# Window attention with group normalisation on one core: the power in two halves, the moments merged, the last low parts on VectorE

## The chip, the cores and the metric

One core of one Trainium2 chip runs the whole program. The metric is the device time of one execution in microseconds; the profile's span (first to last instruction) is a little shorter than the time of the same execution. TensorE does the matrix products, VectorE (DVE in the rows), ScalarE (ACT) and GpSimd (POOL) the elementwise work, and SyncE (SP) and ScalarE issue the DMAs (SPq, ACTq).

## The reference, cut to what matters

```python
x = x + window_attention(group_norm(x))          # x: 8 images of 56 x 88 x 192, float32
# group_norm: 32 groups of 6 channels, mean and variance over one whole image and the group
#   (g - m) / sqrt(var + 1e-5)
# window_attention: windows of 7 x 11 = 77 tokens, 8 heads of 24
#   q, k, v = xw @ qkv_w + qkv_b ;  softmax(q k^T / sqrt(24)) v ;  out @ proj_w + proj_b
```

## The kernel before, in words

**Blocks and steps.** An image is cut into 4 blocks of 14 rows (two rows of windows, 16 windows each); 8 images give 32 blocks. A block is worked in 8 steps of two windows, so there are 256 steps. Every engine has its own hand-written loop over slots i (line 336 for GpSimd, 423 for ScalarE, 630 for VectorE, 748 for TensorE, 263 for SyncE), and in slot i it does one piece of each stage, each with its own lead or lag: step i's scores, row maxima (`neg_max`, L633) and exponentials (`probs`, L464), the output of step i-1, the division of step i-8 (`o32`, L340) and the output projection of step r = i-16 (`P_LAG`). A slot is thus one turn of a software pipeline, and its order on each engine is the order of the lines.

**High and low parts.** Products are made of float16 pairs. A high part is a copy (ScalarE, for the attention output L458, `oT_hi`), the low part is the difference of the float32 value and the high part (for the output L373, `oT_lo`, GpSimd). TensorE's projection (`project`, L715, called at L772) reads both, for a block of 8 steps at a time: at the first step of a block it waits for all 8 low parts (L770). `o32` has two buffers, so the division of a step may not overwrite what the low part of two steps earlier still reads.

**Projection and output.** Step r's projection goes into one PSUM bank, `ps_b`; only in the last block do odd steps go to `ps_q` (`y_bank`, L217), which is free by then. VectorE takes it out (L639) into the x ring, adding x. With one bank TensorE waits for VectorE before each step's projection (`dve_out`, L766). ScalarE's queue stores finished blocks (L382) and the last block in four pieces (L387).

**The softmax denominators** go by DMA: `den` out of `num` (L268), the reciprocal on VectorE (L653), to DRAM (L273) and back, spread over all partitions by four DMAs a step (`inv_all`, L280), all issued by SyncE. L340 multiplies by them.

**Statistics of the next image.** While image g-1 is worked on, VectorE gathers image g's statistics (L495) and, at the end of fixed slots counted back from image g's first step (the constants on line 88, `image_at`), turns them into mean and inverse deviation: 20 slots ahead the mean (L505, L506, after a TensorE product of ones, L682), 19 the deviations (L510, two instructions, one per half of the statistics), 18 their square (L515) and the second moments (L519, two instructions), 17 the variance (L526, L527). 16 slots ahead GpSimd raises the variance to the power -0.5 (`root`, L329 to L331: 112 partitions x 32 groups, one instruction) at the end of its slot, behind `oT_lo`. 15 and 14 slots ahead VectorE refines it by a Newton step (L535, L536, then L539, L540). GpSimd's normalisation (L352, L354) waits for `stats_done` (L348) 12 slots ahead. Seven images go this way (images 1 to 7 in what follows); image 0's statistics are made before the loop. In slots these are i = 32g-20 to 32g-14, so the power of image 7 stands at the end of slot 208.

Of the kernel before, what the change touches and what calls it, by code (L numbers as in the profile page):

```python
# [55 lines left out]
O_LAG = 8  # L56
P_LAG = PAIRS + O_LAG
FIRST, END = -NORM_LEAD, N_PAIRS + P_LAG
# [29 lines left out]
M1, DEV, SQ, DEV2, M2, ROOT, NEWTON, RSTD = 20, 19, 18, 18, 17, 16, 15, 14  # L88
# [7 lines left out]
def window_attention(nc, x, qkv_w, qkv_b, proj_w, proj_b, out):  # L96
# [4 lines left out]
    with ExitStack() as ctx:  # L101
# [63 lines left out]
        dve_inv, dve_out = sem("dve_inv"), sem("dve_out")  # L165
# [51 lines left out]
        def y_bank(r):  # L217
            return ps_q if r >= N_PAIRS - PAIRS and r % 2 else ps_b
# [75 lines left out]
        def _(pool):  # L294
# [34 lines left out]
            def root(g):  # L329
                pool.wait_ge(stat_var, g + 1)  # L330
                nc.gpsimd.tensor_tensor(st_root[:, :], st_var[:, :], half_power[:, :], ALU.pow).then_inc(pool_root, 1)  # L331
# [4 lines left out]
            for i in range(FIRST, END):  # L336
                o = i - O_LAG
                if exists(o):
                    pool.wait_ge(dma_inv_all[o % INV_BUFS], NG * 16 * (o // INV_BUFS + 1))
                    nc.gpsimd.tensor_tensor(o32[o % 2][:, :], num[o % NUM_BUFS][:, :], inv_all[o % INV_BUFS][:, :], ALU.mult)\  # L340
                        .then_inc(pool_o, 1)
# [29 lines left out]
                if exists(o):  # L371
# [4 lines left out]
                if g is not None:  # L376
                    root(g)
# [100 lines left out]
        def _(dve):  # L478
# [29 lines left out]
            def deviations(g):  # L508
                for h in range(2):
                    last = tt(st_dev[:, h, :, :], parts(g)[:, h, :, :, 1],  # L510
                              of_image(mean_all, g).unsqueeze(2).broadcast_to([PART, GROUPS, 2]), ALU.subtract)
                link(last)

            def square(g):
                link(tt(st_sq[:, :, :, :], st_dev[:, :, :, :], st_dev[:, :, :, :], ALU.mult))  # L515

            def second_moments(g):
                for h in range(2):
                    last = nc.vector.scalar_tensor_tensor(out=st_dev[:, h, :, :], in0=st_sq[:, h, :, :], scalar=float(N_PART),  # L519
                                                          in1=parts(g)[:, h, :, :, 2], op0=ALU.mult, op1=ALU.add)  # L520
                last.then_inc(stat_dev, 1)
# [7 lines left out]
            def newton_step(g):  # L529
                if g == 0:  # L530
                    dve.wait_ge(act_root, 1)
                else:
                    dve.wait_ge(pool_root, g)
# [96 lines left out]
            for i in range(FIRST, END):  # L630
# [5 lines left out]
                if exists(r):  # L636
# [4 lines left out]
                        scalar=out_scale[0:PART, :], in1=y, op0=ALU.mult, op1=ALU.add).then_inc(dve_out, 1)  # L641
                if exists(i):
# [33 lines left out]
        def _(pe):  # L676
# [71 lines left out]
            for i in range(FIRST, END):  # L748
# [16 lines left out]
                if exists(r):  # L765
                    reach(pe, dve_out, r if r <= N_PAIRS - PAIRS else r - 1)  # L766
# [86 lines left out]
```

## Time and profile before

| | before |
|---|---|
| median of 3 runs (lowest, highest) | 1455.03 us (1454.76, 1459.71) |
| the profiled execution's own time | 1452.75 us |
| its span | 1450.9 us |
| busy: PE / PEld / DVE / ACT / POOL | 91% / 81% / 72% / 68% / 71% |
| mean granted TensorE clock | 0.987 of full speed |
| the power, L331 | 7 instructions, 38.1 us |
| HBM read, written | 71.49 MB, 31.54 MB |

The busy shares are of the span. A granted clock of 1.00 is TensorE's 2.4 GHz and 0.50 is 1.2 GHz; a mean of 0.987 means that it was at the lower level for some 2.6% of the span. A slot takes about 5 us, a block of eight slots about 41 us.

### The profile page before, as it was taken

The numbers are of one execution on the slowest core, as the hardware profiler recorded it, in microseconds if no ns is written. First come the engines' busy times: TensorE is split into PE (matmuls) and PEld (weight loads), VectorE is DVE, ScalarE is ACT, GpSimd is POOL, SyncE is SP. The second block draws the span as 40 slices with busy tenths as digits, with TensorE's granted clock in tenths as the row PEclk, the third lists the DMA queues.
The fourth block names the chain that finished last, engine by engine and source line by source line (L and its number), as shares of the span: only waits on it lengthen the run. The fifth ranks groups of instructions, "written<-read, shape, count | busy, mean of one in ns | idle before, by whom it ended". The sixth has DMA issues, their size and how long they took to land.

```text
span 1450.9 us, 84355 instructions
## 1 busy us (share of the span) xinstructions
PE 1321.5 (91%) x36480; PEld 1174.7 (81%) x36480; DVE 1049.3 (72%) x2239; ACT 987.0 (68%) x1910; POOL 1027.8 (71%) x1786
## 2 busy tenths in 40 slices
PE   0288899999999999999999999999999999999995
PEld 0277788888888788888888888888888888888884
DVE  5777777777777777777777777777777776666762
ACT  0567677776777677776777767776777667777651
POOL 0547777778777887777777787778777777777433
PEclk9999999999999999999999999999999999999997
DMA  8412233433433334433444334433433322222234
GB/s 146 86 28 57 45 83 83 84 82 71 87 79 81 81 80 86 87 80 64 83 85 83 82 74 85 82 83 75 82 83 62 63 57 59 56 57 59 59 64 107
DMA packets 91236, 109.80 MB, mean 76 GB/s; under 512 B 50018, under 2 KB 83330, under 8 KB 83812
## 3 DMA queue, kind: packets, MB, share of 16 engines
q1 hardware_dynamic: 82996, 72.21, 22.8%
q10 hardware_dynamic: 7872, 32.18, 12.6%
q8 instruction: 291, 4.77, 1.4%
q14 instruction: 77, 0.63, 0.2%
HBM read 71.49 MB, written 31.54 MB: 71 GB/s over the span
## 4 chain that ended last, share of the span: by engine, by line
PE 77%; DVE 10%; POOL 4%; ACT 3%; issue 3%; DMA 2%; SPq 1%; ACTq 0%; POOLq 0%; DVEq 0%
PE ps_a L697 13%; PE ps_b L697 13%; PE ps_q L697 12%; PE ps_k L697 11%; PE ps_a L730 9%; PE ps_s L743 8%; PE ps_s L757 5%; DVE neg_max L633 3%; PE ps_q L793 3%; PE ps_k L826 3%; POOL st_root L331 3%; ACT probs L464 2%; DVE stat L495 2%; DMA x_ring<-in_x 1%; DVE q_hi L659 1%
## 5 line engine op out<-in xcount | busy, mean ns | idle before, releaser
L633 DVE TENSOR_REDUCE neg_max<-ps_s 77x16 bf16<-77x1232 f32 x256 | 369.6, 1444 | 158.1 <-PE ps_s L757 157.7
L373 POOL TENSOR_TENSOR oT_lo<-o,oT_hi 128x308 f16<-128x308 f32 x256 | 193.8, 757 | 266.3 <-ACT oT_hi L458 266.3
L464 ACT ACTIVATE probs<-ps_s,exp_shift,exp_scale 77x1232 f32<-77x1232 f32 x256 | 349.3, 1364 | 5.9 <-PE ps_s L743 4.5
L447 ACT ACTIVATE v_all<-ps_a 77x384 f32<-77x384 f32 x256 | 124.7, 487 | 192.4 <-PE ps_a L697 189.8
L313 POOL TENSOR_TENSOR x_split<-x_norm,x_split 112x128 f16<-112x128 f32 (+1 forms) x496 | 205.8, 436 | 67.1 <-ACT x_split L442 66.8
L697 PE MATMUL ps_a<-wv_hiA,xT 128*128 128x192 f16 x1024 | 213.2, 248 | 6.5 <-ACT num L428 3.4
L340 POOL TENSOR_TENSOR o<-num,inv_all 128x308 f32<-128x308 f32 x256 | 216.2, 845 | 2.9 <-DMA inv_all<-den_dram 2.9
L730 PE MATMUL ps_a<-probs,v_all 77*32 77x77 f32 x8192 | 194.6, 233 | 1.5 <-issue 1.4
L697 PE MATMUL ps_b<-wp_hi,oT_hi 128*112 128x192 f16 x694 | 184.1, 265 | 13.0 <-POOL oT_lo L373 7.5
L697 PE MATMUL ps_k<-xT,wqk_hiA 128*128 128x154 f16 x1024 | 191.4, 235 | 0.0
L648 DVE TENSOR_TENSOR k_lo<-ps_k,k_hi 128x308 f16<-128x308 f32 x256 | 123.1, 481 | 90.1 <-ACT k_hi L453 89.2
L697 PE MATMUL ps_q<-xT,wqk_hiA 128*128 128x154 f16 x1024 | 185.8, 235 | 0.1
L453 ACT ACTIVATE k_hi<-ps_k 128x308 f16<-128x308 f32 x256 | 110.1, 430 | 105.5 <-PE ps_k L697 105.5
L644 DVE TENSOR_TENSOR q_lo<-ps_q,q_hi 128x308 f16<-128x308 f32 x256 | 123.1, 481 | 80.1 <-PE ps_q L793 77.9
L354 POOL TENSOR_TENSOR x_norm<-x_norm,rstd_all 112x384 f32<-112x384 f32 (+1 forms) x248 | 162.1, 653 | 19.4
L697 PE MATMUL ps_b<-wp_hi,oT_lo 128*112 128x192 f16 x694 | 173.3, 250 | 0.1
L697 PE MATMUL ps_b<-wp_lo,oT_hi 128*112 128x192 f16 x694 | 173.2, 250 | 0.0
L434 ACT ACTIVATE xT<-ps_k 128x336 f16<-128x336 f16 x347 | 168.3, 524 | 5.3 <-PE ps_k L826 5.3
L730 PEld LDWEIGHTS ps_a<-probs,v_all 77*32 77x32 f32 x8192 | 146.1, 109 | 26.5 <-issue 2.5
L352 POOL TENSOR_TENSOR x_norm<-x_ring,mean_all 112x384 f32<-112x384 f32 (+1 forms) x248 | 161.5, 651 | 1.4 <-DVE x_split L613 1.4
L428 ACT ACTIVATE num<-ps_a 128x308 f32<-128x308 f32 x256 | 109.3, 427 | 68.8 <-PE ps_a L730 62.4
L458 ACT ACTIVATE oT_hi<-o 128x308 f16<-128x308 f32 x256 | 117.6, 459 | 27.7 <-POOL o L340 27.7
(147 smaller groups left out, 3757.5 us busy)
## 6 DMA issues: line engine op xcount, KB each, us to landing
inv_all<-den_dram SPq DMA_DIRECT2D x1024, 38.5 KB, 2.2
out<-x_ring ACTq DMA_DIRECT2D x248, 115.5 KB
x_ring<-in_x SPq DMA_DIRECT2D x240, 115.5 KB
den<-num SPq DMA_DIRECT2D x256, 4.8 KB
den_dram<-inv SPq DMA_DIRECT2D x256, 4.8 KB
x_ring<-in_x ACTq DMA_DIRECT2D x16, 115.5 KB
out<-x_ring ACTq DMA_DIRECT2D x1, 336.0 KB
out<-x_ring ACTq DMA_DIRECT2D x2, 168.0 KB
```

The costliest lines, as they stand in the source:

```text
L313: return nc.gpsimd.tensor_tensor(out, a, b, ALU.subtract)
L340: nc.gpsimd.tensor_tensor(o32[o % 2][:, :], num[o % NUM_BUFS][:, :], inv_all[o % INV_BUFS][:, :], ALU.mult)\
L352: nc.gpsimd.tensor_tensor(x4, raw, of_group(mean_all, g, tiles), ALU.subtract).then_inc(pool_centred, 1)
L354: nc.gpsimd.tensor_tensor(x4, x4, of_group(rstd_all, g, tiles), ALU.mult).then_inc(pool_norm, 1)
L373: nc.gpsimd.tensor_tensor(oT_tokens(oT_lo, o), by_column(o32[o % 2]), oT_tokens(oT_hi, o), ALU.subtract).then_inc(pool_oT, 1)
L434: last = nc.scalar.activation(xT_tokens(parity(x_s), t0 + c), xT_psum(x_bank(x_s), c), ACT.Copy)
L447: nc.scalar.activation(v_all[v % V_BUFS][:, :, 0:HD], ps_a[0:TOK, 0:2 * CH].rearrange("p (h d) -> p h d", d=HD), ACT.Copy)\
L464: nc.scalar.activation(probs[i % 2][:, :, :].rearrange("p g (a n) -> p g a n", a=4), scores(), ACT.Exp, bias=exp_shift[0:TOK, :], scale=ex ...
L633: nc.vector.tensor_reduce(neg_max[:, :, :, HD:HD + 1].rearrange("p a g e -> p g (a e)"), scores(), AXIS.X, ALU.max, negate=True).then_inc( ...
L644: tt(heads(q_lo), heads(ps_q), heads(q_hi), ALU.subtract).then_inc(dve_q, 1)
L697: last = mm(dst, lhsT, rhs, start=first and n == 0, stop=n == len(pairs) - 1, skip_group_check=True)
L730: last = mm(o, v_all[s % V_BUFS][:, HEADS * w + NG * j + g, :], probs[s % 2][:, g, at:at + TOK], start=True, stop=True, skip_group_check=True)
```

## The change

The power is made in two instructions of 16 groups each, the first at the end of slot 32g-16, the second at the end of slot 32g-15; the Newton steps move one slot later each, to 32g-14 and 32g-13. The deviations become one instruction, the factor `N_PART` moves from the second moments into the square, and the second moments become one addition. For the last four steps (252 to 255) the low part is made by VectorE, between L639 and L644 of its slot, on a new semaphore; GpSimd keeps only the division for them, and waits for VectorE's low part of two steps earlier. The projections of the last two blocks alternate between `ps_b` and `ps_q`, where it was the last block only.

```diff
+LAST = 4
-M1, DEV, SQ, DEV2, M2, ROOT, NEWTON, RSTD = 20, 19, 18, 18, 17, 16, 15, 14
+M1, DEV, SQ, DEV2, M2, ROOT, ROOT2, NEWTON, RSTD = 20, 19, 18, 18, 17, 16, 15, 14, 13
 def y_bank(r):
-    return ps_q if r >= N_PAIRS - PAIRS and r % 2 else ps_b
+    return ps_q if r >= N_PAIRS - 2 * PAIRS and r % 2 else ps_b
...
-def root(g):
+def root(g, half):
     pool.wait_ge(stat_var, g + 1)
-    nc.gpsimd.tensor_tensor(st_root[:, :], st_var[:, :], half_power[:, :], ALU.pow).then_inc(pool_root, 1)
+    at = slice(half * GROUPS // 2, (half + 1) * GROUPS // 2)
+    nc.gpsimd.tensor_tensor(st_root[:, at], st_var[:, at], half_power[:, at], ALU.pow).then_inc(pool_root, 1)
...
     pool.wait_ge(dma_inv_all[o % INV_BUFS], NG * 16 * (o // INV_BUFS + 1))
+    if o == N_PAIRS - LAST + 1:
+        pool.wait_ge(pool_oT, N_PAIRS - LAST)
+    reach(pool, dve_oT, o - 1 - (N_PAIRS - LAST))
     nc.gpsimd.tensor_tensor(o32[o % 2][:, :], num[o % NUM_BUFS][:, :], inv_all[o % INV_BUFS][:, :], ALU.mult)
...
-if exists(o):
+if exists(o, N_PAIRS - LAST):
     pool.wait_ge(act_oT, o + 1)
     nc.gpsimd.tensor_tensor(oT_tokens(oT_lo, o), by_column(o32[o % 2]), oT_tokens(oT_hi, o),
                             ALU.subtract).then_inc(pool_oT, 1)
 g = image_at(i, ROOT)
 if g is not None:
-    root(g)
+    root(g, 0)
+g = image_at(i, ROOT2)
+if g is not None:
+    root(g, 1)
...
 def deviations(g):
-    for h in range(2):
-        last = tt(st_dev[:, h, :, :], parts(g)[:, h, :, :, 1],
-                  of_image(mean_all, g).unsqueeze(2).broadcast_to([PART, GROUPS, 2]), ALU.subtract)
-    link(last)
+    link(tt(st_dev[:, :, :, :], parts(g)[:, :, :, :, 1],
+            of_image(mean_all, g).unsqueeze(1).unsqueeze(3).broadcast_to([PART, 2, GROUPS, 2]), ALU.subtract))
 def square(g):
-    link(tt(st_sq[:, :, :, :], st_dev[:, :, :, :], st_dev[:, :, :, :], ALU.mult))
+    link(nc.vector.scalar_tensor_tensor(out=st_sq[:, :, :, :], in0=st_dev[:, :, :, :], scalar=float(N_PART),
+                                        in1=st_dev[:, :, :, :], op0=ALU.mult, op1=ALU.mult))
 def second_moments(g):
-    for h in range(2):
-        last = nc.vector.scalar_tensor_tensor(out=st_dev[:, h, :, :], in0=st_sq[:, h, :, :], scalar=float(N_PART),
-                                              in1=parts(g)[:, h, :, :, 2], op0=ALU.mult, op1=ALU.add)
-    last.then_inc(stat_dev, 1)
+    tt(st_dev[:, :, :, :], st_sq[:, :, :, :], parts(g)[:, :, :, :, 2], ALU.add).then_inc(stat_dev, 1)
-        dve.wait_ge(pool_root, g)
+        dve.wait_ge(pool_root, 2 * g)
...
+o = i - O_LAG
+if N_PAIRS - LAST <= o < N_PAIRS:
+    dve.wait_ge(act_oT, o + 1)
+    tt(oT_tokens(oT_lo, o), by_column(o32[o % 2]), oT_tokens(oT_hi, o), ALU.subtract).then_inc(dve_oT, 1)
...
-reach(pe, dve_out, r if r <= N_PAIRS - PAIRS else r - 1)
-if r == N_PAIRS - PAIRS + 1:
+reach(pe, dve_out, r if r <= N_PAIRS - 2 * PAIRS else r - 1)
+if r == N_PAIRS - 2 * PAIRS + 1:
     pe.wait_ge(dve_q, N_PAIRS)
 if r % PAIRS == 0:
-    pe.wait_ge(pool_oT, r + PAIRS)
+    pe.wait_ge(pool_oT, min(r + PAIRS, N_PAIRS - LAST))
+if r == N_PAIRS - PAIRS:
+    pe.wait_ge(dve_oT, LAST)
```

## Rows read from the trace of the kernel before

**Rows 1.** The page: the chain that ended last, share of the span by line.

```profile
PE ps_a L697 13%; PE ps_b L697 13%; PE ps_q L697 12%; PE ps_k L697 11%; PE ps_a L730 9%; PE ps_s L743 8%; PE ps_s L757 5%; DVE neg_max L633 3%; PE ps_q L793 3%; PE ps_k L826 3%; POOL st_root L331 3%; ACT probs L464 2%; DVE stat L495 2%; DMA x_ring<-in_x 1%; DVE q_hi L659 1%
```

**Rows 2.** VectorE's timeline, row maxima alone (start, length, what; in brackets idle before).

```profile
155.89 1.44 DVE L633 TENSOR_REDUCE neg_max<-ps_s 77x16 bf16<-77x1232 f32 x1 [0.35 <-PE ps_s L757]
...
180.67 1.44 DVE L633 TENSOR_REDUCE neg_max<-ps_s 77x16 bf16<-77x1232 f32 x1 [0.66 <-PE ps_s L757]
...
1168.39 1.44 DVE L633 TENSOR_REDUCE neg_max<-ps_s 77x16 bf16<-77x1232 f32 x1 [0.35 <-PE ps_s L757]
...
1173.74 1.44 DVE L633 TENSOR_REDUCE neg_max<-ps_s 77x16 bf16<-77x1232 f32 x1 [0.76 <-PE ps_s L757]
...
1181.29 1.45 DVE L633 TENSOR_REDUCE neg_max<-ps_s 77x16 bf16<-77x1232 f32 x1 [1.81 <-PE ps_s L757]
...
1193.26 1.45 DVE L633 TENSOR_REDUCE neg_max<-ps_s 77x16 bf16<-77x1232 f32 x1 [0.73 <-PE ps_s L757]
...
1295.49 1.45 DVE L633 TENSOR_REDUCE neg_max<-ps_s 77x16 bf16<-77x1232 f32 x1 [0.76 <-PE ps_s L757]
...
1316.32 1.45 DVE L633 TENSOR_REDUCE neg_max<-ps_s 77x16 bf16<-77x1232 f32 x1 [0.73 <-PE ps_s L757]
```

**Rows 3.** GpSimd's timeline around the power of image 7.

```profile
1172.72 5.43 POOL L331 TENSOR_TENSOR st_root<-st_var,half_power 112x32 f32<-112x32 f32 x1
1178.11 0.83 POOL L340 TENSOR_TENSOR o<-num,inv_all 128x308 f32<-128x308 f32 x1
1178.91 0.52 POOL L352 TENSOR_TENSOR x_norm<-x_ring,mean_all 112x192 f32<-112x192 f32 x1
...
1180.96 0.77 POOL L373 TENSOR_TENSOR oT_lo<-o,oT_hi 128x308 f16<-128x308 f32 x1
```

**Rows 4.** ScalarE's timeline in slot 209, and TensorE's at the start of slot 210.

```profile
1176.51 0.43 ACT L453 ACTIVATE k_hi<-ps_k 128x308 f16<-128x308 f32 x1 [0.34 <-PE ps_k L697]
...
1180.85 0.32 PE L757 MATMUL ps_s<-k_hi,q_hi 25*128 25x77 f16 x16 [2.21 <-ACT probs L464]
```

**Rows 5.** Stretches behind image 3's and image 7's power (last columns: clock, DMA, GB/s).

```profile
506.00:513.00 7.00, 5.58 (x162) 5.05 (x163) 4.47 (x9) 4.99 (x9) 6.55 (x14) 1.00 0.38 74
1182.00:1188.00 6.00, 5.93 (x137) 5.34 (x135) 3.49 (x7) 2.73 (x5) 3.92 (x8) 0.72 0.18 26
```

**Rows 6.** Timelines of VectorE, GpSimd and TensorE around image 7's moments.

```profile
1156.38 1.61 DVE L510 TENSOR_TENSOR st_dev<-stat,mean_all 112x64 f32<-112x64 f32 x2
1158.03 1.44 DVE L633 TENSOR_REDUCE neg_max<-ps_s 77x16 bf16<-77x1232 f32 x1
...
1162.85 0.62 DVE L519 SCALAR_TENSOR_TENSOR st_dev<-st_sq,stat 112x64 f32<-112x64 f32 x2
...
1156.23 0.85 POOL L340 TENSOR_TENSOR o<-num,inv_all 128x308 f32<-128x308 f32 x1
1157.04 0.87 POOL L352 TENSOR_TENSOR x_norm<-x_ring,mean_all 112x384 f32<-112x384 f32 x1
...
1156.82 0.39 PE L757 MATMUL ps_s<-k_hi,q_hi 25*128 25x77 f16 x16
```

**Rows 7.** By tile, all instructions of a line: ns min/median/max, first and last start.

```profile
L510 DVE TENSOR_TENSOR st_dev<-stat,mean_all x16: 223/788/899, 42.3 to 1157.1; 112x64 f32<-112x64 f32 x16
...
L331 POOL TENSOR_TENSOR st_root<-st_var,half_power x7: 5428/5428/5486, 160.2 to 1172.7; 112x32 f32<-112x32 f32 x7
```

**Rows 8.** The end: GpSimd and TensorE in time; the inv_all DMAs from 1430.

```profile
1434.20 0.83 POOL L340 TENSOR_TENSOR o<-num,inv_all 128x308 f32<-128x308 f32 x1
...
1436.49 0.38 PE L697 MATMUL ps_b<-wp_hi,oT_hi 128*112 128x192 f16 x1 [7.48 <-POOL oT_lo L373]
...
L280 SPq DMA_DIRECT2D inv_all<-den_dram x5: 366/422/422, 1429.7 to 1431.6; - x5
...
DMA to landing us min/median/max: 1.9/1.9/1.9
```

**Rows 9.** The groups by line: VectorE's low part of k (count, busy, mean ns).

```profile
L648 DVE TENSOR_TENSOR k_lo<-ps_k,k_hi 128x308 f16<-128x308 f32 x256 | 123.1, 481 | 90.1 <-ACT k_hi L453 89.2 <-issue 1.0
```

More of the change, by code:

```diff
@@ L164, in window_attention @@
         dve_max, dve_q_hi, dve_q, dve_k = sem("dve_max"), sem("dve_q_hi"), sem("dve_q"), sem("dve_k")
-        dve_inv, dve_out = sem("dve_inv"), sem("dve_out")
+        dve_inv, dve_out, dve_oT = sem("dve_inv"), sem("dve_out"), sem("dve_oT")
         pool_o, pool_oT, pool_x = sem("pool_o"), sem("pool_oT"), sem("pool_x")
```

## The prediction

> **What bounds the kernel now.** I read the chain that ended last first: some three quarters of it are TensorE's lines, and the one GpSimd line on it is the power, L331, with 3% of the span from seven instructions [rows 1]. So TensorE sets the pace of a slot, and the power breaks in. Next I read the row maxima, one per slot, as a clock of the pipeline: from one start to the next is one slot. Four slots without image work take 1316.32 - 1295.49 = 20.83 us. The four slots 208 to 211, which start with the slot that ends in image 7's power, take 1193.26 - 1168.39 = 24.87, 4.04 more; image 1's take 180.67 - 155.89 = 24.78, 3.95 more [rows 2]. Over the seven images the same reading gives 26.5 us, of which 0.6 in image 6 lie ahead of its power. That is 25.9 us to be won at most.
>
> What are the 4 us? GpSimd is in the power for 5.43 us [rows 3]. ScalarE copies `k_hi` at 1176.51, and would be ready for `oT_hi` of slot 209 at about 1176.9 [rows 4]; but that needs the division L340, which ends only at 1178.94 [rows 3]. The exponentials stand behind `oT_hi` on ScalarE, the next scores wait for them, and TensorE sits idle for 2.21 us [rows 4]. So lateness of L340 goes to TensorE one for one. Slot 209 takes 7.55 us (1173.74 to 1181.29) [rows 2], where a slot of its kind takes 5.3. The two slots after it take another 11.97 [rows 2], 1.8 more than normal, and there TensorE's granted clock is 0.72 over six us, which is the 1.2 GHz level for some 3.4 us; it had stood idle just before. Behind image 3's power the clock stays at 1.00, so the fall does not follow every such wait [rows 5].
>
> **The power in two halves.** The trace has only one size of it, 32 groups in 5.43 us, seven times almost alike [rows 7]. Bounds for a half: 2.72 if all of it goes with the groups, 5.43 if none does. The nearest rows are GpSimd's own instructions of two sizes: L352 takes 0.52 for 192 elements [rows 3] and 0.87 for 384 [rows 6], so 0.17 is fixed. I take (5.43 - 0.17) / 2 + 0.17 = 2.80 us.
>
> Step through image 7 with it. The first half starts at 1172.72 and L340 at 1175.5, so its division ends at 1176.35, before ScalarE asks at 1176.9: the first slot loses nothing. From L340 to `oT_lo` GpSimd needs 1180.96 - 1178.11 = 2.85, and `oT_lo` 0.73 more [rows 3], so the second half runs from 1179.1 to 1181.9 and slot 210's division ends at 1182.7. ScalarE asks one slot of 5.3 later than before, at 1182.2. **Lateness 0.5 to 0.6**, I take 0.55. After it the same 2.85 us of work leave GpSimd back in time in slot 211. I count no clock fall for a wait this short.
>
> The Newton steps: the first now comes at the end of slot 210, when the second half has ended 1.7 us before it, and its two operations lie under the 0.55. The second comes at the end of slot 211 and is followed by GpSimd's wait for it in slot 212 (L348). What is queued behind that wait on GpSimd is the normalisation L352 and L354, the split and this slot's `oT_lo`; it holds them by about 0.5, and the slot's idle time takes that up. On VectorE I count 0.2 for the next maximum (0 if all is hidden, 0.75 if it goes like the deviations below).
>
> After: 0.55 + 0.2 = 0.75 an image, 5.2 in all. **Gain 25.9 - 5.2 = 20.7 us.**
>
> **The moments.** The two deviations take 1.61 us for 64 elements each [rows 6], where one alone took 0.22 at the least [rows 7]. GpSimd's L340 ends at 1157.08 and its L352 at 1157.91; each deviation ends within 0.1 of one of them [rows 6]. So an operation of VectorE with both inputs in SBUF waits for the GpSimd instruction then running, and the price is one wait per instruction, not per element. One merged instruction would wait for L340 and end at about 1157.25. The scores of that slot were done by 1156.82 + 0.39 = 1157.21, and the maximum began only at 1158.03 [rows 6]: gain 0.75. The Trainium skill gives this rule too (SBUF — State Buffer, the single rule on the shared port pair); the trace agrees, with 0.79 against 0.22. The square costs as much as before. The two second moments took 0.62 together [rows 6], the first behind a GpSimd instruction; the merged addition saves the second's share, between 0.1 and 0.3, I take 0.15. **0.9 an image, seven times: 6.2 us** (bounds 0 and 7.5). Image 0's setup gains 0.1.
>
> **The end.** In the last steps GpSimd alternates division, wait for ScalarE, low part. The last division starts at 1434.20, and TensorE starts the last block at 1436.49, having waited 7.48 us for the low part [rows 8]. With VectorE making the low parts the next thing late is the data: the last `inv_all` DMA is issued at 1431.6 and lands 1.9 later, at 1433.5 [rows 8]. SyncE's queue issues these DMAs back to back and nothing in the change is ahead of them there. So the last division gains 0.7. Its low part, on VectorE with GpSimd idle by then, costs about what VectorE's low part of k costs, 0.48 [rows 9], against 0.74 to 0.77 on GpSimd [rows 3]: 0.3 more. **1.0 us** (bounds -1 and 2). Queued behind VectorE's new waits are L639 of steps 245 to 248; TensorE's projection of 247 needs 245's, of 248 needs 246's, and both come before the last low part. The rule of the port pair speaks against moving this operation, as it has both inputs in SBUF: each of the first three could wait for one division of 0.83, but the last, which counts, finds GpSimd idle. The second bank for steps 240 to 247 saves waits of TensorE ahead of those 7.48 us of idleness: 0.
>
> **Sum.** 20.7 + 6.2 + 0.1 + 1.0 = 28.0 us, of the profiled execution: span 1450.9 to 1422.9, its own time 1452.75 to 1424.75. The median of the runs stands 2.3 above that execution, so I forecast 1427.0.
>
> **The rivals.**
>
> *A, the power has a fixed price.* If most of the 5.43 us is paid per instruction, two instructions pay it twice. For it: seven equal durations [rows 7], and no second size in the trace. Against: GpSimd's other instructions have 0.17 fixed, and 32 groups of a power would be a plausible 0.16 us each. With a half of h GpSimd is late by 0.55 + 2 (h - 2.8) in all, since it catches up nowhere between the two. If all is fixed, h is 5.43 and that is 5.8, with 0.2 behind it 6.0 against 3.7 now: 16 us more over seven images, less 7.3 for the rest, 1464; and if both halves bring the clock fall of 1.8, 25 more, 1489. I put it at 1477. It decides from h = 4.3, where 3.55 + 0.2 is all that the power costs now, and from h = 4.8 the gain of the moments is gone too. The Trainium skill (GPSIMD Engine Reference, Instruction dispatch) says that the first call of freshly loaded code pays about 6 us unseen in the profile, and otherwise tens of cycles per instruction. If the power's code were fetched for each call, this rival would hold; no run here shows it yet.
>
> *B, a part is fixed,* about 1 us: half 3.2, slot 210 late by 1.4. That costs 0.8 an image, 6 in all, and with a clock fall in some of them 6 more: 1433 to 1439.
>
> *C, the short wait still brings the clock down.* Each image then loses another 1.6 to 1.8: 1439. For it: five of the seven images show a fall now. Against: they had 2.2 us of idleness, and image 3 with as much shows none [rows 5].
>
> *D, the merged moments gain nothing,* because the merged instruction is passed by GpSimd's next one and waits for both: 1433.
>
> *E, the end gets worse.* VectorE's waits hold its other work and the last block starts a microsecond late: 1429. Alone it changes no verdict.
>
> **Chances.** The forecast 0.68; A 0.06; B 0.09; C 0.07; D 0.07; E 0.03. A measurement of this kernel can tell about 0.5%, 7 us, from no change. All but A give faster by more than that, and of A half or more: faster 0.94, same 0.02, slower 0.04. The range reaches down by what my counts of lateness could be too large (0.75 an image, 5 us) and a little of the moments: 1420. Upwards it takes in B, C and D: 1440.
>
> **What would show it.** L331 14 times at 2.8 us, in place of 7 at 5.43; the row maxima of slots 208 to 212 at 5.35, 5.35, 5.9 and 5.0; TensorE's wait for the exponentials down from 2.2 to under 0.7 in those slots; clock 1.00 throughout the loop and only the end at the low level; L510 eight times at 0.8, no longer 16; the last division starting as its DMA lands; the last block's first product 1.0 us sooner, counted from the last row maximum. It would be wrong if L331's mean is above 3.3, if the clock still falls behind the powers, or if the maxima of slots 204 to 208 keep their distance.

## The result: 4 us faster, where 28 were forecast

| | before | after |
|---|---|---|
| median (lowest, highest), runs | 1454.76 us (1452.29, 1462.16), 19 | 1450.46 us (1442.65, 1456.16), 19 |
| ratio after/before, 95% | | 0.9967 [0.9952, 0.9981] |
| profiled execution, its span | 1452.75, 1450.9 us | 1455.08, 1453.3 us |
| mean granted clock | 0.987 | 0.984 |

The forecast of 1427.0 and the whole range of 1420 to 1440 were missed. The change gains some 4 us in the median, and less than the 0.5% that a measurement can tell with comfort. The runs of after spread with the clock, from 1442.65 to 1452.57 us at a mean of 0.990 and 0.991 to 1453.3 to 1456.2 at 0.983 to 0.985, and the profiled execution is at the slow end, so I compare stretches of it, not its span.

**The instructions did what the prediction said of them, but for one.** All instructions of a line, after the change (duration in ns, minimum/median/maximum; first and last start):

```profile
L333 POOL TENSOR_TENSOR st_root<-st_var,half_power x14: 2892/2900/2958, 159.3 to 1179.8; 112x16 f32<-112x16 f32 x14
L539 DVE TENSOR_TENSOR newton<-st_root x8: 192/3206/3293, 47.6 to 1184.2; 112x32 f32<-112x32 f32 x8
L517 DVE TENSOR_TENSOR st_dev<-stat,mean_all x8: 518/846/854, 42.3 to 1157.7; 112x128 f32<-112x128 f32 x8
L521 DVE SCALAR_TENSOR_TENSOR st_sq<-st_dev x8: 845/850/949, 42.8 to 1162.6; 112x128 f32<-112x128 f32 x8
L525 DVE TENSOR_TENSOR st_dev<-st_sq,stat x8: 535/542/557, 43.8 to 1163.5; 112x128 f32<-112x128 f32 x8
```

Half a power takes 2.90 us where I had 2.80. The deviations, one instruction now, take 0.85 in place of two that took up to 1.61 together [rows 6]. But the first operation of the Newton step, L539, takes 3.21 us, seven times: 0.19 is what it needs (its minimum, in image 0's setup, when GpSimd is idle). GpSimd's timeline around it, image 7:

```profile
1179.77 2.90 POOL L333 TENSOR_TENSOR st_root<-st_var,half_power 112x16 f32<-112x16 f32 x1
1182.64 0.83 POOL L345 TENSOR_TENSOR o<-num,inv_all 128x308 f32<-128x308 f32 x1
1183.43 0.52 POOL L357 TENSOR_TENSOR x_norm<-x_ring,mean_all 112x192 f32<-112x192 f32 x1
1184.04 0.52 POOL L359 TENSOR_TENSOR x_norm<-x_norm,rstd_all 112x192 f32<-112x192 f32 x1
1184.52 0.69 POOL L314 TENSOR_TENSOR x_split<-x_norm,x_split 112x64 f16<-112x64 f32 x2
1185.15 0.30 POOL L375 COPY xT<-xT 64x112 f16<-64x112 f16 x1
1185.39 0.76 POOL L378 TENSOR_TENSOR oT_lo<-o,oT_hi 128x308 f16<-128x308 f32 x1
1186.12 0.83 POOL L345 TENSOR_TENSOR o<-num,inv_all 128x308 f32<-128x308 f32 x1
1186.91 0.51 POOL L357 TENSOR_TENSOR x_norm<-x_ring,mean_all 112x192 f32<-112x192 f32 x1
1187.50 0.58 POOL L359 TENSOR_TENSOR x_norm<-x_norm,rstd_all 112x192 f32<-112x192 f32 x1
```

VectorE in the same stretch, and TensorE's two waits behind it:

```profile
1184.18 3.29 DVE L539 TENSOR_TENSOR newton<-st_root 112x32 f32<-112x32 f32 x1
1187.51 0.19 DVE L540 TENSOR_TENSOR newton<-newton,st_var 112x32 f32<-112x32 f32 x1
1187.73 1.45 DVE L637 TENSOR_REDUCE neg_max<-ps_s 77x16 bf16<-77x1232 f32 x1
```

```profile
1185.38 0.32 PE L765 MATMUL ps_s<-k_hi,q_hi 25*128 25x77 f16 x16 [0.80 <-ACT probs L472]
...
1189.23 0.31 PE L803 MATMUL ps_q<-ident_aug,neg_max 77*128 77x77 bf16 x4 [1.73 <-DVE neg_max L637]
```

L539 arrives at 1184.18, within GpSimd's L359, and ends at 1187.47. After that GpSimd goes through five more rows that touch or overlap, from the split L314 to L357, and the hold ends 0.05 after the last of them, L357 at 1187.42, where GpSimd pauses for 0.08 us: L359 waits on a semaphore for L357. The scores were there at about 1185.7 (1185.38 + 0.32), and the row maximum begins only at 1187.73. So TensorE now waits twice in that slot: 0.80 for the exponentials, as foreseen (0.55), and 1.73 for the maximum, which nobody had foreseen. Then the clock falls:

```profile
1188.00:1192.00 4.00, 2.77 (x70) 2.47 (x70) 2.78 (x6) 2.04 (x3) 2.19 (x6) 0.79 0.29 39
1192.00:1198.00 6.00, 6.00 (x124) 5.38 (x126) 2.90 (x6) 1.86 (x5) 2.94 (x6) 0.57 0.18 50
```

In the column of the clock stand 0.79 and 0.57; before it was 0.72 over six us at this place [rows 5]. Over the loop the lower level lasts 6.8 us behind the powers of four images; before it lasted 3.4 behind four and 6.8 behind one. The row maxima show the sum (times of start, slots 208 to 212):

```profile
1169.01 1.44 DVE L637 TENSOR_REDUCE neg_max<-ps_s 77x16 bf16<-77x1232 f32 x1 [0.35 <-PE ps_s L765]
1174.35 1.44 DVE L637 TENSOR_REDUCE neg_max<-ps_s 77x16 bf16<-77x1232 f32 x1 [0.76 <-PE ps_s L765]
1179.67 1.45 DVE L637 TENSOR_REDUCE neg_max<-ps_s 77x16 bf16<-77x1232 f32 x1 [0.72 <-PE ps_s L765]
...
1193.76 1.44 DVE L637 TENSOR_REDUCE neg_max<-ps_s 77x16 bf16<-77x1232 f32 x1 [1.07 <-PE ps_s L765]
```

Slots 208 and 209 take 5.34 and 5.32, as forecast (5.35 each; before, slot 209 took 7.55 [rows 2]). Slot 210 takes 1187.73 - 1179.67 = 8.06, not 5.9. The four together take 24.75, against 24.87 before: **the stall of the power is gone, and a hold of VectorE as long has come one slot later.**

The end gained nothing:

```profile
1436.19 0.83 POOL L345 TENSOR_TENSOR o<-num,inv_all 128x308 f32<-128x308 f32 x1 [1.19 <-DMA inv_all<-den_dram]
```

```profile
1438.18 0.38 PE L705 MATMUL ps_b<-wp_hi,oT_hi 128*112 128x192 f16 x1 [5.79 <-DVE oT_lo L649]
```

The last division starts as its DMA lands, as forecast. But that DMA comes later than forecast: the last division starts 22.0 us behind the last row maximum, 21.3 before, and from that maximum to the end it takes 39.1 us, against 38.1 before.

For the experiments I use a ledger from the row maxima, summed over the seven images: slots 32g-20 to 32g-17 ("moments") and the eight from 32g-16 ("power"). For comparison: the eight slots from 32g on, which have neither moments nor a power, take 40.7 to 41.3 us in before, 286.8 over the seven images.

| | moments | power | last maximum to end |
|---|---|---|---|
| before | 150.6 | 310.0 | 38.1 |
| after | 145.9 | 315.0 | 39.1 |

### The profile page after: what moved, and what is told of

It is laid out like the page before. It is cut to its first block, busy times and chain, and to the rows that moved or that the text cites. A ratio compares the mean times of both kernels' runs of the same rounds, so it can differ in the third digit from the quotient of the medians.

```text
span 1453.3 us, 84349 instructions
## 1 busy us (share of the span) xinstructions
PE 1325.1 (91%) x36480; PEld 1178.3 (81%) x36480; DVE 1057.5 (73%) x2227; ACT 987.4 (68%) x1910; POOL 1026.8 (71%) x1789
## 4 chain that ended last, share of the span: by engine, by line
PE 81%; DVE 9%; ACT 3%; issue 3%; DMA 2%; POOL 1%; SPq 1%; ACTq 0%; POOLq 0%; DVEq 0%
PE ps_a L705 14%; PE ps_b L705 13%; PE ps_q L705 13%; PE ps_k L705 12%; PE ps_a L738 10%; PE ps_s L751 9%; PE ps_s L765 5%; PE ps_k L836 3%; PE ps_q L803 3%; DVE neg_max L637 3%; DMA x_ring<-in_x 2%; DVE newton L539 2%; ACT probs L472 1%; DVE stat L503 1%; DVE q_hi L667 1%
## 5 line engine op out<-in xcount | busy, mean ns | idle before, releaser
L378 POOL TENSOR_TENSOR oT_lo<-o,oT_hi 128x308 f16<-128x308 f32 x252 | 190.7, 757 | 261.3 <-ACT oT_hi L466 260.7
L314 POOL TENSOR_TENSOR x_split<-x_norm,x_split 112x128 f16<-112x128 f32 (+1 forms) x496 | 205.7, 436 | 66.4 <-ACT x_split L450 66.2
L345 POOL TENSOR_TENSOR o<-num,inv_all 128x308 f32<-128x308 f32 x256 | 216.2, 845 | 7.4 <-DMA inv_all<-den_dram 7.4
L738 PE MATMUL ps_a<-probs,v_all 77*32 77x77 f32 x8192 | 198.1, 234 | 1.2 <-issue 0.7
L705 PE MATMUL ps_b<-wp_hi,oT_hi 128*112 128x192 f16 x684 | 181.0, 265 | 10.5 <-DVE oT_lo L649 5.8
L359 POOL TENSOR_TENSOR x_norm<-x_norm,rstd_all 112x384 f32<-112x384 f32 (+1 forms) x248 | 161.9, 653 | 19.4
L705 PE MATMUL ps_b<-wp_lo,oT_hi 128*112 128x192 f16 x684 | 170.2, 249 | 0.0
L705 PE MATMUL ps_b<-wp_hi,oT_lo 128*112 128x192 f16 x684 | 170.1, 249 | 0.0
L357 POOL TENSOR_TENSOR x_norm<-x_ring,mean_all 112x384 f32<-112x384 f32 (+1 forms) x248 | 162.0, 653 | 4.2 <-DVE rstd_all L544 2.8
L667 DVE CAST q_hi<-ps_q 128x308 f16<-128x308 f32 x256 | 119.2, 466 | 23.9 <-PE ps_q L705 23.3
```

The lines of the kernel that those rows point to most:

```text
L314: return nc.gpsimd.tensor_tensor(out, a, b, ALU.subtract)
L357: nc.gpsimd.tensor_tensor(x4, raw, of_group(mean_all, g, tiles), ALU.subtract).then_inc(pool_centred, 1)
L359: nc.gpsimd.tensor_tensor(x4, x4, of_group(rstd_all, g, tiles), ALU.mult).then_inc(pool_norm, 1)
L378: nc.gpsimd.tensor_tensor(oT_tokens(oT_lo, o), by_column(o32[o % 2]), oT_tokens(oT_hi, o), ALU.subtract).then_inc(pool_oT, 1)
L667: copy(heads(q_hi), heads(ps_q)).then_inc(dve_q_hi, 1)
L705: last = mm(dst, lhsT, rhs, start=first and n == 0, stop=n == len(pairs) - 1, skip_group_check=True)
```

## The experiments

**1. Both Newton steps one slot later,** at the end of the slot ahead of the one in which GpSimd waits for them.

```diff
-... ROOT, ROOT2, NEWTON, RSTD = 20, 19, 18, 18, 17, 16, 15, 14, 13
+... ROOT, ROOT2, NEWTON, RSTD = 20, 19, 18, 18, 17, 16, 15, 13, 13
```

> The change with one thing moved: the first Newton step goes from the end of slot 32g-14 to the end of slot 32g-13, where the second already is. Theory Q (the multiplication L539 lands in a stretch in which GpSimd runs one instruction behind the other, is held for 3.2 us until that stretch has its first pause, and this is what stops TensorE by 1.7 us and brings its clock down): in slot 32g-13 GpSimd has caught up and stands waiting for the Newton steps, so L539 lasts under 0.9, slot 210 takes 5.9 to 6.1 in place of 8.06, TensorE's clock stays at 1.00 through the loop, and the time is 1424 to 1434. Rival H (the two halves themselves, with their 0.8 us wait of TensorE for the exponentials, bring the clock down and cost the time, and the Newton step only coincides): the clock still falls behind most powers, and the time is above 1440.

Measured: 1431.91 us (1429.62 to 1433.63), ratio 0.9820 [0.9798, 0.9843]. The ledger has 145.6, 292.4 and 38.8; image 7's slots take 5.35, 5.32, 6.06 and 5.30. The Newton step (all instructions of the line, then the clock behind image 7's power):

```profile
L539 DVE TENSOR_TENSOR newton<-st_root x8: 193/631/703, 48.3 to 1173.3; 112x32 f32<-112x32 f32 x8
```

```profile
1173.00:1179.00 6.00, 5.68 (x178) 4.83 (x181) 4.90 (x11) 4.21 (x9) 4.94 (x9) 1.00 0.31 65
1179.00:1185.00 6.00, 5.64 (x163) 5.15 (x164) 3.97 (x7) 4.92 (x10) 5.58 (x10) 1.00 0.19 43
```

The hold is 0.63, over one instruction: L539 arrives in a division, and GpSimd's next instruction has to wait for the Newton steps themselves. The clock stays at 1.00 through the whole loop. One number in the source is worth 18.5 us against after by the medians (21 by the two ratios). The place of the Newton step is the cause of most of the shortfall.

**2 to 4. One part of the change at a time,** each added to the kernel before: the power in halves with the Newton steps moved as in the change; the moments; the tail (low parts on VectorE, two banks).

```diff
 # 2: root(g, half) in slots 32g-16 and 32g-15, NEWTON 14, RSTD 13; nothing else
 # 3: deviations, square, second_moments of after; nothing else
 # 4: LAST = 4, dve_oT, y_bank of after; nothing else
```

> The kernel before with only the power in two halves and the Newton steps one slot later. Theory Q: the whole gain of this part is eaten by the held multiplication: L539 3.2 us seven times, falls of the clock behind most powers, time 1453 to 1459 against 1454.5 before. Rival T (the halves gain, and the end of the kernel loses it again): under 1440.

> The kernel before with only the moments in three operations. Both theories: the deviations save one wait for a GpSimd instruction (slots 204 to 208 from 21.5 to 20.6 us), 6 us over seven images, 1447 to 1450. If a rival is right that an earlier start of the power only moves the waiting, it is 1454.

> The kernel before with only the end changed: the last four low parts on VectorE and the last two blocks in two banks. Theory Q: worth between -1 and +1 us, 1453 to 1456, since the last inv_all DMA then sets the last division. Rival T (the end gives back what the power gains): 3 us or more slower than before.

| | median, us | ratio | moments, power |
|---|---|---|---|
| 2, power | 1456.38 | 0.9995 [0.9971, 1.0020] | 151.8, 310.8 |
| 3, moments | 1451.28 | 0.9957 [0.9935, 0.9979] | 145.4, 311.7 |
| 4, tail | 1457.07 | 0.9996 [0.9977, 1.0016] | 150.6, 309.4 |

What after gains comes from the moments: 5.2 us by the ledger of experiment 3, 4.7 in after (6.2 forecast). The halves alone gain nothing, with the same L539 of 3.21 us; the tail gains nothing either (last maximum to end 37.9).

**5. One pause for GpSimd.** The Newton steps stay where the change has them. GpSimd gets one wait, on its own semaphore, for its own last instruction, ahead of the split of slot 32g-14.

```diff
+                    if image_at(i, NEWTON) is not None:
+                        pool.wait_ge(pool_norm, n - PAIRS + 1)
                     xs = x_step(x_split, x_s)
```

> The changed kernel with one wait more on GpSimd, in slot 32g-14 alone: ahead of the split it waits for its own normalisation to be complete, a pause of some 0.1 us in the stretch that it otherwise runs without one. Theory Q (the held multiplication is let in at a pause of GpSimd, and only there): L539 gets in at that pause and lasts 0.4 to 0.7 in place of 3.2, slot 210 takes under 6.5, and the time is 1428 to 1440. Rival F (it is let in by turn or by which instruction runs, and a pause makes no difference, or the pause is not what matters between L357 and L359): L539 stays at 3 us or more, and the time stays at 1448 to 1457.

Measured: 1433.01 us (1432.37 to 1433.68), ratio 0.9831 [0.9817, 0.9844]; ledger 146.1, 291.4.

```profile
L541 DVE TENSOR_TENSOR newton<-st_root x8: 193/332/412, 48.1 to 1164.8; 112x32 f32<-112x32 f32 x8
```

Same slot, same operation, same load on GpSimd, and the hold is 0.33 in place of 3.21. The wait that lets VectorE in costs nothing that the ledger shows. So it was neither the operation nor the slot as such, but that GpSimd went from one instruction to the next without a pause.

**6. The first Newton step through PSUM,** so that no operation of it has two inputs in SBUF. It takes three operations in place of two.

```diff
-link(tt(newton[:, :], st_root[:, :], st_root[:, :], ALU.mult))
-link(tt(newton[:, :], newton[:, :], st_var[:, :], ALU.mult))
+link(copy(square_ps, st_root[:, :]))                       # square_ps: a spare piece of ps_q
+link(tt(square_ps, square_ps, st_root[:, :], ALU.mult))
+link(tt(newton[:, :], square_ps, st_var[:, :], ALU.mult))
```

> The changed kernel with the first Newton step, in its place at the end of slot 32g-14, made of operations with at most one input in SBUF: the root is copied into a free part of a PSUM bank, squared there against the SBUF copy, and multiplied by the variance, three operations in place of two. GpSimd's stretch without a pause stays as it is. Theory Q (what is held is an operation with two inputs in SBUF): none of the three lasts over 0.4, slot 210 takes 5.9 to 6.3, the time is 1428 to 1440. Rival W (any VectorE write or read of SBUF is held by the stretch, or the hold comes from the semaphore of the root): the first of them lasts about 3 us, and the time stays near 1450.

Measured: 1432.53 us (1432.03 to 1434.78), ratio 0.9830 [0.9816, 0.9844]; ledger 146.8, 292.5.

```profile
L544 DVE COPY ps_q<-st_root x7: 173/177/185, 171.8 to 1167.9; 112x32 f32<-112x32 f32 x7
L545 DVE TENSOR_TENSOR ps_q<-ps_q,st_root x7: 199/199/200, 172.0 to 1168.1; 112x32 f32<-112x32 f32 x7
L546 DVE TENSOR_TENSOR newton<-ps_q,st_var x7: 191/191/191, 172.2 to 1168.4; 112x32 f32<-112x32 f32 x7
```

None is held (image 0 keeps the old form), in the slot in which L539 stood for 3.2 us. It takes both: two inputs in SBUF on VectorE, and an unbroken chain on GpSimd. The Trainium skill has the first half (SBUF — State Buffer, Who interferes with whom, and the summary for kernel authors): an operation of VectorE with both inputs in SBUF contends with GpSimd's reads, and the one that comes second blocks until the first has finished. The trace agrees on who contends, but the skill's measure, one instruction, is short by five rows of GpSimd here.

**7. The power in quarters,** 8 groups each ahead of `oT_lo` in slots 32g-16 to 32g-13, both Newton steps in 32g-13.

```diff
+for quarter in range(QUARTERS):
+    g = image_at(i, ROOT - quarter)
+    if g is not None:
+        root(g, quarter)
 if exists(o, N_PAIRS - LAST):
     pool.wait_ge(act_oT, o + 1)
```

> The changed kernel with the power in four pieces of 8 groups, in slots 32g-16 to 32g-13, ahead of oT_lo, where GpSimd stands waiting for ScalarE, and both Newton steps at the end of slot 32g-13. From 5.43 for 32 groups and 2.90 for 16 a piece of 8 should take 1.63 us. Theory Q with the halves' lateness as the rest of the cost: no slot is late by more than 0.3, slots 208 to 210 take 5.35, 5.3, 5.3 to 5.5, the clock stays up in the loop, and the time is 1420 to 1428, under that of the kernel with the late Newton step (1432). If that lateness costs nothing it is 1432.

**8. The halves two slots apart,** in 32g-16 and 32g-14, both Newton steps in 32g-13.

```diff
-... ROOT, ROOT2, NEWTON, RSTD = 20, 19, 18, 18, 17, 16, 15, 14, 13
+... ROOT, ROOT2, NEWTON, RSTD = 20, 19, 18, 18, 17, 16, 14, 13, 13
```

> The changed kernel with the halves two slots apart (32g-16 and 32g-14) and both Newton steps at the end of slot 32g-13. Each half alone leaves the division of the next slot in time (ending about 0.4 before ScalarE asks, and after the second, in a shorter slot, about 0.1 late). Theory Q: slot 210 takes 5.35, slot 211 4.9 to 5.4, time 1422 to 1430. If the halves cost by themselves wherever they stand, it is that of the kernel with the late Newton step, 1432.

The quarters: 1429.06 us (1422.63 to 1430.37), ratio 0.9808 [0.9794, 0.9822], ledger 145.1, 288.3; that is 1 us above the range I expected. The spaced halves: 1438.76 us (1436.44 to 1440.60), ratio 0.9869 [0.9853, 0.9885], ledger 145.7, 299.6, 9 us above the range, and behind image 1's power the clock falls as well. The lines of 7, and then the same Newton operation in 8:

```profile
L334 POOL TENSOR_TENSOR st_root<-st_var,half_power x28: 1627/1630/1689, 158.5 to 1160.3; 112x8 f32<-112x8 f32 x28
L538 DVE TENSOR_TENSOR newton<-st_root x8: 193/906/1179, 48.9 to 1162.3; 112x32 f32<-112x32 f32 x8
```

```profile
L539 DVE TENSOR_TENSOR newton<-st_root x8: 191/2169/2248, 47.2 to 1175.6; 112x32 f32<-112x32 f32 x8
```

A quarter costs 1.63 us, so the power is 0.16 us a group and about 0.36 for each instruction: (5.43 - 1.63) / 24 and 1.63 - 8 x 0.158; it gives 2.90 for a half. In 8 every slot is punctual at first (5.35, 5.36, 5.33), and then one takes 6.85: the second half stands directly ahead of the Newton step and has left GpSimd behind again, so L539 is held over L314, L375, L378 and L345 until GpSimd has to wait for the step itself. Where the power stands matters less than where GpSimd is when VectorE asks.

**9. A map of the holds.** To the kernel before, in each of the slots 20 to 235, one product of 112 x 32 elements on VectorE, both inputs in SBUF, its result unused, at six places of the slot in turn.

```diff
+def look(i, place):
+    if 20 <= i < 236 and (i * 5 + i // 8) % 6 == place:
+        tt(probe[:, :], probe_in[:, :], probe_in[:, :], ALU.mult)
```

> The kernel before with one small multiplication more on VectorE in nearly every slot (two inputs in SBUF, 112x32, result unused), at six places of the slot in turn, so that it arrives in front of and within every kind of GpSimd instruction. It measures what holds such an operation. Theory Q (let in only where GpSimd pauses: before L354, which waits for L352, and where it waits for another engine): a multiplication that arrives in an idle GpSimd takes 0.2; one that arrives in L313, L370 ahead of an idle stretch is let in at the end of L370; one that arrives in L373 is held over L340 and L352 as well, 1.5 to 2.2 us. Rival I (one wait for the instruction then running, as the prediction had it): none above 0.95, the one that arrives in L373 ends with L373. The kernel's own time rises by the held ones and is of no interest.

The 216 products take 0.17 to 0.75 us. Those that find GpSimd idle (47) take 0.17 or 0.18. One that arrives in `oT_lo` is held to 0.05 after its end, though the division follows at once (VectorE, then GpSimd):

```profile
781.19 0.56 DVE L635 TENSOR_TENSOR probe<-probe_in 112x32 f32<-112x32 f32 x1
```

```profile
780.95 0.75 POOL L375 TENSOR_TENSOR oT_lo<-o,oT_hi 128x308 f16<-128x308 f32 x1 [0.62 <-ACT oT_hi L460]
781.66 0.84 POOL L342 TENSOR_TENSOR o<-num,inv_all 128x308 f32<-128x308 f32 x1
```

36 products look like this one, and none is held over a second instruction. My theory, that only a pause lets VectorE in, falls as it was worded: **with a punctual GpSimd one instruction is the rule**, which is what rows 6 had shown and what I had built on. And four products that arrived in a running power took 0.18, so the power itself holds nobody:

```profile
1019.44 0.18 DVE L635 TENSOR_TENSOR probe<-probe_in 112x32 f32<-112x32 f32 x1
```

```profile
1016.33 5.42 POOL L333 TENSOR_TENSOR st_root<-st_var,half_power 112x32 f32<-112x32 f32 x1
```

The same run has the long hold too, in the kernel's own Newton step. The products push L537 and L538 later, and in two images of seven L538 arrives as L356 starts, just behind GpSimd's pause and with GpSimd late after the power (VectorE, then GpSimd):

```profile
338.59 3.54 DVE L538 TENSOR_TENSOR newton<-newton,st_var 112x32 f32<-112x32 f32 x1
```

```profile
338.58 0.52 POOL L356 TENSOR_TENSOR x_norm<-x_norm,rstd_all 112x192 f32<-112x192 f32 x1
```

It is held over the same six rows as L539 in after, though VectorE itself wrote its input. But the two operations just ahead of it met the same late GpSimd and were held for one instruction each: the product in the division, 0.67, and L537 in L354, 0.56. Nor was the Newton step of before, which also arrived in the division behind the power, held for longer, though L352 touches that division [rows 3]:

```profile
1178.24 0.75 DVE L535 TENSOR_TENSOR newton<-st_root 112x32 f32<-112x32 f32 x1
```

Every long hold so far has a GpSimd that is behind; not every operation that meets one is held for long.

**10 and 11. Versions without the holds.** 10 is 7 with both Newton steps through PSUM; 11 also takes mean, deviations, square and second moments through PSUM.

```diff
+link(tt(dev_ps, parts(g)[:, :, :, :, 1], mean_ps..., ALU.subtract))       # 11: dev_ps, mean_ps in ps_q
+link(copy(st_dev[:, :, :, :], dev_ps))
+link(nc.vector.scalar_tensor_tensor(out=dev_ps, in0=dev_ps, scalar=float(N_PART),
+                                    in1=st_dev[:, :, :, :], op0=ALU.mult, op1=ALU.mult))
+tt(st_dev[:, :, :, :], dev_ps, parts(g)[:, :, :, :, 2], ALU.add).then_inc(stat_dev, 1)
```

> The kernel with four pieces, with both Newton steps through PSUM, so that no operation of theirs has two inputs in SBUF (one operation more). Theory Q: the 1.18 us for which the first multiplication is held at the end of slot 32g-13 goes, about 0.7 us an image, and the time is 3 to 6 us under that of the four pieces (1429). If the rest of that slot's length is GpSimd's lateness, it stays at 1429.

> As the one before, and the mean, the deviations, their square and the second moments too go through PSUM, again with no operation of two inputs in SBUF (two operations more an image). Theory Q: slots 32g-20 to 32g-17 go from 20.7 to about 20.0 us, 4 to 5 us over seven images: 1418 to 1424. If what is left in those slots is TensorE's own work for the statistics, nothing is gained on the one before.

10: 1428.47 us (1427.45 to 1430.61), ratio 0.9808 [0.9791, 0.9825], ledger 145.8, 286.9. 11: **1421.60 us** (1419.51 to 1426.51), ratio 0.9760 [0.9739, 0.9782], ledger 142.4, 286.8. The moments in 11, all eight images:

```profile
L524 DVE COPY st_dev<-ps_q x8: 280/280/293, 42.2 to 1134.6; 112x128 f32<-112x128 f32 x8
L525 DVE SCALAR_TENSOR_TENSOR ps_q<-ps_q,st_dev x8: 299/300/300, 42.5 to 1134.9; 112x128 f32<-112x128 f32 x8
L529 DVE TENSOR_TENSOR st_dev<-ps_q,stat x8: 320/327/331, 42.9 to 1135.2; 112x128 f32<-112x128 f32 x8
```

10 is no faster than 7 (3 to 6 us less were expected): without the hold of 0.9 us slots 32g-16 to 32g-13 are 3.1 us shorter over the seven images, and the four slots behind them are 1.7 longer. The power's ledger is at the 286.8 of eight slots without a power, so nothing of the power is left to win there. In 11 the square needs 0.30 in place of 0.85, the second moments 0.33 in place of 0.54. The 0.85 of L521, before and after, was mostly a hold too. 11 is the fastest version, 29 us under after by the medians; the ledger of its moments accounts for 3.4 of the 6.9 us between 10 and 11.

**12. The map again, with GpSimd behind.** Kernel 1, and in two blocks of each image a spare power of 16 groups (result unused) at the end of slots 0 and 1 of the block, and the product of experiment 9 in slots 1, 2 and 3.

```diff
+if in_backlog(i, 0, 1):
+    nc.gpsimd.tensor_tensor(spare[i % 2][:, :], probe_in[:, 0:GROUPS // 2], half_power[:, 0:GROUPS // 2], ALU.pow)
...
+if in_backlog(i, 1, 3) and (i + i // 8) % 6 == place:
+    tt(probe[i % 8 % 4][:, :], probe_in[:, :], probe_in[:, :], ALU.mult)
```

> The kernel after with both Newton steps in slot 32g-13 (as in the first experiment), and beside it, in two of the four blocks of every image, which have no image's statistics on GpSimd: a power of 16 spare groups at the end of the first and of the second slot of the block on GpSimd, and one unused product of 112 x 32 elements with both inputs in SBUF on VectorE in each of the slots 1, 2 and 3 of the block, in turn at six places of the slot. The spare powers leave GpSimd late by some 0.6 to 3 us until it catches up in slot 3. This is the map of the ninth experiment taken again with GpSimd behind. Theory B (while GpSimd is behind, its instructions follow each other with no wait still to be met, and an operation of VectorE that arrives in one of them is held until GpSimd's next real pause): of the products that arrive in an instruction of GpSimd other than the power, a good part takes 1.2 us and more, over two to seven instructions. The rival (a hold lasts for one instruction, and the 3.2 us of the first Newton operation come of something about that operation, its input just written by the power for one): none of the products takes over 0.9 us, as in the ninth experiment. In neither does a product that arrives in a running power take over 0.2 us. The time is about 14 blocks x 1 to 4 us above the first experiment, 1445 to 1490, which is not what the run is for.

All 42 products, then one of them with VectorE's next instruction, then GpSimd beside it:

```profile
L645 DVE TENSOR_TENSOR probe<-probe_in x42: 181/689/2867, 209.4 to 1274.7; 112x32 f32<-112x32 f32 x42
```

```profile
215.85 2.85 DVE L645 TENSOR_TENSOR probe<-probe_in 112x32 f32<-112x32 f32 x1
218.63 1.43 DVE L650 TENSOR_REDUCE neg_max<-ps_s 77x16 bf16<-77x1232 f32 x1
```

```profile
211.00 2.89 POOL L393 TENSOR_TENSOR spare<-probe_in,half_power 112x16 f32<-112x16 f32 x1
...
215.75 0.69 POOL L320 TENSOR_TENSOR x_split<-x_norm,x_split 112x64 f16<-112x64 f32 x2
216.38 0.30 POOL L381 COPY xT<-xT 64x112 f16<-64x112 f16 x1
216.62 0.76 POOL L384 TENSOR_TENSOR oT_lo<-o,oT_hi 128x308 f16<-128x308 f32 x1
217.34 0.83 POOL L351 TENSOR_TENSOR o<-num,inv_all 128x308 f32<-128x308 f32 x1
218.14 0.51 POOL L363 TENSOR_TENSOR x_norm<-x_ring,mean_all 112x192 f32<-112x192 f32 x1
218.73 0.53 POOL L365 TENSOR_TENSOR x_norm<-x_norm,rstd_all 112x192 f32<-112x192 f32 x1
```

The product arrives in the split, is held over the copy, the low part, the division and the centring, and ends at 218.70, 0.05 after L363 and inside the pause of 0.08 ahead of L365. Seven products of 42 look like this (2.66 to 2.87), six more take 1.39 to 1.41 over two instructions, and one 1.18, also over two. None of the 216 of experiment 9 took over 0.75. Nothing here was just written by the power, and no statistics are involved: **the long hold belongs to a GpSimd that is behind.** The rival, which had everything under 0.9, falls. My statement is not the whole rule either: in the slot after the first spare power GpSimd is behind too, but seven products are held over the two instructions of the split alone (0.62) and seven over the division alone (0.76 to 0.84), and only after the second power do they wait for GpSimd's pause. In slot 3 all 14 take 0.18 or 0.19. And in every run it is a power that puts GpSimd behind; a lateness that comes of something else was not tried. The six of 1.4 us arrive in the last 0.06 us of a power, so a power that is about to hand over to the next instruction does not let VectorE in first. One run, 1455.36 us; its time was not the question.

## Why the prediction was wrong

**The step that failed: "The Newton steps".** It said that the first one comes at the end of slot 210, when the second half has ended 1.7 us before it, and that "its two operations lie under the 0.55". Place and time were right: the half ends at 1182.67 (1179.77 + 2.90) and L539 starts at 1184.18. The price was not. I had read off rows 6 that an operation of VectorE with both inputs in SBUF waits "for the GpSimd instruction then running", and took that for the whole rule. Rows 6 show a GpSimd that is on time; the Newton step of before meets a late one, and happened to be held for one instruction too (L535, 0.75). The change puts the operation behind a half power, in the one stretch in which GpSimd is late and runs seven instructions in a row; there it waits for the chain, 3.21 us. The prediction had GpSimd late at this place, and it had the two engines at odds; it did not put the two together. Shown by experiments 1, 5, 6 (each removes one condition and is 17 to 19 us faster than after) and 12 (both conditions made afresh, and the hold is back). What else decides between one instruction and the whole chain stays open.

**What of the rest held,** counted in experiments 1 to 4 and 6, in which the hold is absent or a part stands alone:

- *The power in halves: gain 20.7.* The mechanism was right: slots 208 and 209 take what was forecast. By the prediction's own reading, four slots from 32g-16 against 20.83, before has 26.5 us too much over the seven images, experiment 1 has 9.2 and experiment 6, where nothing of the first Newton step is held, 6.0. That is 1.3 and 0.86 an image, where 0.75 was forecast. A part of the difference is the half, 2.90 where I took 2.80 (0.36 fixed, not 0.17): by the prediction's own 0.55 + 2 (h - 2.8) the lateness is then 0.75, and TensorE waits 0.80 in after. In experiment 1 the first Newton operation is held for 0.63 besides. The ledger of eight slots gains less, 310.0 - 292.4 = 17.6 in experiment 1 and 17.5 in experiment 6; in 6 the four slots behind take 3.0 more than in before, and why is open.
- *The moments: gain 6.2.* 5.2 in experiment 3, 4.7 in after (seven times 0.9 would be 6.3, a slip of no weight). One instruction is held once; that a merged one passes and waits twice (rival D) did not happen. That the square "costs as much as before" was right and hid something: it was being held all along.
- *The end: gain 1.0.* None. I had the last DMA land at 1433.5 whatever GpSimd does, 0.7 ahead of the last division. With the tail alone (experiment 4) the division waits for its DMA four times running, up to 2.34 us, and the last one starts 21.4 us behind the last row maximum, as before (1434.20 - 1412.88 = 21.3); in after it is 22.0. So the data sets the time, and it comes later than I had it. In all three traces SyncE issues without a pause from the last `den` on; its last issue ends 19.1 us behind the last row maximum in before, 19.8 in experiment 4 and 20.4 in after. What lengthens the issuing was not tried. Of rival E the mechanism is there: in experiment 4 TensorE waits 4.54 us for L643, which stands on VectorE behind the new low part; but TensorE has 4.4 more to wait after it, and it costs nothing.
- *"I count no clock fall for a wait this short"* held: in experiments 1, 5 and 6 TensorE waits some 0.8 us in slot 210 and the loop's clock stays at 1.00. With 0.80 and 1.73 in one slot it falls, behind four images of seven. Rival C is out, and the clock's share of the shortfall came through the hold.
- *Rivals A and B:* the power is nearly all per group. Out.

The sum without the failed step: 17.6 + 5.2 + 0 = 22.8 of the 28.0 forecast; experiment 1 gives 24.7 in the medians and 19.1 in the spans. The hold then took 18.5 of it back (1450.46 - 1431.91): 1.7 to 2.5 us in slot 32g-14 of each image (8.06 against 6.06 in image 7), and in the four images whose clock falls another 2.1 to 2.6 in the slots that follow.

The result lay outside every rival for the same reason. None of the five had VectorE held over more than two instructions of GpSimd (that was D, at the moments), though the change moved an operation that can be held next to the latest stretch of GpSimd. The price of that case was in no row of before, and should have been bounded by the chain, not by one instruction: up to 3 us an image.

## What to carry to other kernels

When an operation of VectorE with two inputs in SBUF is moved, look where GpSimd is when it arrives: on time, it costs the rest of one GpSimd instruction; behind, it can cost the whole chain up to GpSimd's next pause. Put such operations where GpSimd is about to wait (experiment 1), give GpSimd a wait that costs nothing (5), or take one input from PSUM (6). Just behind a wait is no good place: there the long holds of after and of experiment 9 began. And when a long instruction is cut in pieces, ask what its lateness used to shield: what comes into the first slot after it inherits it.

## What the runs showed of the hardware that I had not expected

- An operation that needs 0.19 us was held for 3.21 us until the sixth row of GpSimd had ended, and let in within 0.05 us of a pause of 0.08 us (after; again in experiment 12, 2.85 us over five rows, and in experiment 9, 3.54 over six). One wait of GpSimd on its own semaphore brings it to 0.33 (experiment 5).
- The same kind of operation is held over one instruction only, 0.75 at the most in 216, when GpSimd is on time (experiment 9), though its instructions touch there as well. With a GpSimd that is behind both occur: L535 of before, 0.75, was let in between two touching instructions right behind the power. Which of two touching instructions lets VectorE in is open. The Trainium skill (GPSIMD Engine Reference, the note that consecutive Pool instructions are no barrier between its cores) says that each of GpSimd's cores starts the next instruction as soon as it has finished its own share. If such a stagger keeps the shared port in use, it would fit; no run here shows it.
- A running power holds nobody (0.18 in four of four), unless it ends within 0.06 us.
- A power of one value per partition costs 0.16 us on GpSimd, and 0.36 once per instruction: 1.63, 2.90 and 5.43 us for 8, 16 and 32.
